# The down product of the second mixture of experts as one fp32 product

**Profiler page.** How to read it: one execution, slowest core, us unless ns; L and a number is a source line. 1 busy time by engine, 2 the same in 40 slices (tenths; PEclk the granted TensorE clock), 3 DMA queues, 4 the chain that set the end, 5 groups by cost and what they waited for, 6 DMA issues and landing times.

```text
span 1193.7 us, 18329 instructions
## 1 busy us (share of the span) xinstructions
PE 963.6 (81%) x5196; PEld 697.3 (58%) x5196; DVE 800.0 (67%) x2668; ACT 627.5 (53%) x1875; POOL 572.0 (48%) x629
## 2 busy tenths in 40 slices
PE   6440699994687988888888888888988888988887
PEld 6320488883464665666566556566655665655555
DVE  3526377663575886796688689769868877764445
ACT  2631366662243755665656566566565656654441
POOL 2477533334556347456454654645565453541220
PEclk9975699998798999898989899999899899997669
DMA  9799587662701001021102202101220200200000
GB/s 274 239 366 350 177 278 278 238 223 87 76 5 29 8 5 37 8 38 20 22 10 32 38 5 39 23 18 14 28 38 5 39 5 10 33 13 10 10 1 10
DMA packets 126520, 93.72 MB, mean 79 GB/s; under 512 B 77546, under 2 KB 105684, under 8 KB 121684
## 3 DMA queue, kind: packets, MB, share of 16 engines
q1 hardware_dynamic: 121268, 82.05, 25.3%
q0 software_dynamic: 4096, 8.40, 2.6%
q10 hardware_dynamic: 1056, 2.10, 0.6%
HBM read 59.46 MB, written 33.06 MB: 78 GB/s over the span
## 4 chain that ended last, share of the span: by engine, by line
PE 47%; DVE 20%; POOL 14%; issue 8%; ACT 8%; DMA 2%; SPq 0%; DVEq 0%; POOLq 0%; ACTq 0%
POOL xs_dram L526 5%; PE U L1154 5%; PE U L1155 5%; PE U L1158 5%; PE M L1367 4%; PE M L1361 4%; PE M L1394 4%; DVE xin L990 3%; ACT pr L781 3%; PE Y L1154 2%; PE U L1164 2%; PE M L1406 2%; PE Y L1158 2%; DVE h L1032 2%; PE Y L1155 2%
## 5 line engine op out<-in xcount | busy, mean ns | idle before, releaser
L589 POOL TENSOR_TENSOR h_lo<-h,h_hi 128x512 fp32r<-128x512 f32 x128 | 165.6, 1294 | 224.6 <-ACT h_hi L752 224.5
L781 ACT ACTIVATE pr<-M,nmax 128x128 f32<-128x128 f32 x512 | 181.0, 371 | 69.6 <-DVE nmax L1092 69.2
L1092 DVE CUSTOM_DVE_ANT_0 M<-M,mneg 128x128 f32<-128x128 f32 x512 | 132.7, 320 | 48.4 <-PE M L1361 47.5
L786 ACT ACTIVATE pT<-M 128x512 f32<-128x512 f32 x128 | 76.4, 597 | 132.5 <-PE M L1367 132.3
L1154 PE MATMUL U<-xn_hi,w_hi 128*128 128x512 f32 x256 | 130.9, 511 | 9.6 <-DVE h L1036 5.0
L1032 DVE SCALAR_TENSOR_TENSOR h<-h,U 128x512 f32<-128x512 f32 x128 | 87.5, 684 | 53.5 <-ACT h L746 53.1
L1367 PE MATMUL M<-ident,pr 128*128 128x128 f32 x512 | 93.9, 312 | 26.2 <-ACT pr L781 21.0
L1155 PE MATMUL U<-xn_hi,w_lo 128*128 128x512 f32 x256 | 111.1, 434 | 0.0
L1158 PE MATMUL U<-xn_lo,w_hi 128*128 128x512 f32 x256 | 110.3, 431 | 0.0
L752 ACT ACTIVATE h_hi<-h 128x512 fp32r<-128x512 f32 x128 | 81.8, 639 | 49.6 <-DVE h L1036 47.8
L781 ACT ACTIVATION_READ_ACCUMULATOR pr<-M,nmax 128x1 f32 x512 | 107.2, 209 | 0.0
(11 more groups left out here) (322 smaller groups left out, 2324.2 us busy)
## 6 DMA issues: line engine op xcount, KB each, us to landing
wt<-w_dram SPq DMA_DIRECT2D x23, 1024.0 KB, 4.8
w_dram<-wt SPq DMA_DIRECT2D x8, 1024.0 KB, 7.9
xs_dram<-xr SPq DMA_DIRECT2D x1, 5888.0 KB, 19.7
ys_dram<-acc SPq DMA_DIRECT2D x12, 256.0 KB, 2.2
key_stack<-k_dram SPq DMA_DIRECT2D x48, 64.0 KB
wt<-k_dram SPq DMA_DIRECT2D x48, 64.0 KB
ys_dram<-part SPq DMA_DIRECT2D x11, 256.0 KB, 2.2
pr<-in_L_xattn_W SPq DMA_DIRECT2D x8, 256.0 KB, 6.3
```

Of the source, the lines that this page charges most:

```text
L589: nc.gpsimd.tensor_tensor(h_lo[i % 4][:, :], h32[i % 3][:, :], h_hi[i % 4][:, :].bitcast(fp32), ALU.subtract).then_inc(lo_done, 1)
L781: done = nc.scalar.activation(pr[i % 2][:, c], bank[:, c], ACT.Exp, bias=nmax[i % 4][:, r:r + 1], scale=-1.0, accum_out=rsum[b % 2][:, HB ...
L786: nc.scalar.activation(pT[i % 2][:, :], bank[:, :], ACT.Copy).then_inc(emptied, 1)
L1092: ins = nc.vector.tensor_tensor_reduce(bank[:, c], bank[:, c], mneg[i // HB % 2][:, :], 1.0, BIG, ALU.add, ALU.min, nmax[i % 4][:, r:r + 1])
```

**Starting point.**

| | us |
|---|---|
| median of 3 runs | 1195.33 (1193.63 to 1198.79) |
| span of the profiled execution | 1193.7 |
| TensorE busy (matmul) | 963.6 (81%) |
| VectorE busy | 800.0 (67%) |
| ScalarE busy | 627.5 (53%) |
| GpSimd busy | 572.0 (48%) |

**Reference program.**

```python
x = x + tanh(g_xattn[0]) * moe8(layernorm(x), ctx)           # 8 experts, top 2 by ctx, relu
x = x + tanh(g_ffn[0])   * moe4(layernorm(x))                # 4 experts, all computed, top 2 weighed
x = x + tanh(g_xattn[1]) * attention(layernorm(x), ctx, mask)  # 16 heads of width 8
x = x + tanh(g_ffn[1])   * fp4_mlp(layernorm(x))             # 352 wide, quantised in blocks of 16

def moe4(x):                                                 # w1, w3: 4 x 128 x 512, w2: 4 x 512 x 128
    h = silu(einsum('td,edf->etf', x, w1)) * einsum('td,edf->etf', x, w3)
    return einsum('te,etd->td', gates, einsum('etf,efd->etd', h, w2))
```

**Modification.** The down product takes h32 and w2 as they are, in fp32, in one call of the matmul. The steps "hi" (ScalarE) and "lo" (GpSimd) are gone from the orders, w2 is loaded whole into w2_f after the other pieces, without the staging and the two splits, and the tanh that reuses an h32 buffer waits for the down product of three chunks earlier where it waited for that chunk's remainder. The times in the tables stay as they were for all other steps.

```diff
-        w2_hi, w2_lo = sb("w2_hi", [P, E1, F], fp32r), sb("w2_lo", [P, E1, F], fp32r)
+        w2_f = sb("w2_f", [P, E1, F])
...
-            pieces.append((w2[e].rearrange("(c p) n -> p c n", p=P), w2_hi[:, e, :], w2_lo[:, e, :]))
...
                     load_piece(2 * E0 + 4 + i)
+                elif 2 * E0 + 4 + i < NP + E1:
+                    e = 2 * E0 + 4 + i - NP
+                    sp.dma_start(w2_f[:, e, :].rearrange("p (c n) -> p c n", c=FC), w2[e].rearrange("(c p) n -> p c n", p=P)).then_inc(w2_loaded, 16)
...
-                elif what == "lo":
-
-                    pool.wait_ge(hi_done, i + 1)
-                    nc.gpsimd.tensor_tensor(h_lo[i % 4][:, :], h32[i % 3][:, :], h_hi[i % 4][:, :].bitcast(fp32), ALU.subtract).then_inc(lo_done, 1)
...
                     if i >= 3:
-                        act.wait_ge(lo_done, i - 2)
+                        act.wait_ge(down_done, i - 2)
                     nc.scalar.activation(h32[i % 3][:, :], U[0][:, :], ACT.Tanh, scale=0.5).then_inc(tanh_done, 1)
-                elif what == "hi":
-
-                    act.wait_ge(swiglu_done, i + 1)
-                    if i >= 4:
-                        act.wait_ge(down_done, i - 3)
-                    nc.scalar.activation(h_hi[i % 4][:, :], h32[i % 3][:, :], ACT.Copy).then_inc(hi_done, 1)
...
                 elif what == "down":
-                    pe.wait_ge(hi_done, i + 1)
+                    if i == 0:
+                        pe.wait_ge(w2_loaded, 16 * E1)
+                    pe.wait_ge(swiglu_done, i + 1)
...
-                    product(Y[:, :], w2_hi[:, e, cs], w2_lo[:, e, cs], h_hi[i % 4][:, :], h_lo[i % 4][:, :],
-                            start=(c == 0), stop=(c == FC - 1), lo_made=(lo_done, i + 1)).then_inc(down_done, 1)
+                    nc.tensor.matmul(Y[:, :], w2_f[:, e, cs], h32[i % 3][:, :], start=(c == 0), stop=(c == FC - 1)).then_inc(down_done, 1)
```

More of the change, by code:

```diff
@@ L49 @@
          "f_g": 184.32, "f_u": 184.68, "f_ht": 202.83, "f_dn": 210, "qs": 115, "rT": 143.5}
-ACT_AT = {"xnT": -21.52, "logits": -8.93, "tanh": -0.24, "hi": 4.82, "cbc": 13.22, "nxT": 109.82, "q": 110.57,
+ACT_AT = {"xnT": -21.52, "logits": -8.93, "tanh": -0.24, "cbc": 13.22, "nxT": 109.82, "q": 110.57,
           "exp": 120.17, "pt": 124.92, "f_xt": 184.23, "f_g": 185.55, "f_ht": 202.94, "qs": 116, "rT": 144}
@@ L55 @@
           "f_x2": 179.55, "f_gu": 187.21, "f_h0": 192.03, "f_h2": 196.04, "f_dn": 212.4, "qs": 116.6, "rs": 142.5, "mix2": -34.4}
-POOL_AT = {"gather": -81.52, "ln": -28.71, "logits": 3.52, "lo": 4.92, "acc": 31.22, "resid": 103.86, "a_ln": 105.86,
+POOL_AT = {"gather": -81.52, "ln": -28.71, "logits": 3.52, "acc": 31.22, "resid": 103.86, "a_ln": 105.86,
            "f_ln": 170.25, "f_x1": 179.75, "f_x3": 184.72, "f_h1": 192.91, "f_h3": 198.01}
@@ L60 @@
         "pair": ("f_xt", "f_dn", "f_ln", "f_x0", "f_x1", "f_x2", "f_x3", "f_h0", "f_h1", "f_h2", "f_h3", "store"),
-        "chunk": ("up", "down", "tanh", "hi", "gated", "swiglu", "lo"),
+        "chunk": ("up", "down", "tanh", "gated", "swiglu"),
         "expert": ("cbc", "combine", "acc"),
@@ L274, in flamingo_kernel @@
         staged, wsplit_hi, wsplit, w_stored = [sem(f"staged{i}") for i in range(4)], sem("wsplit_hi"), sem("wsplit"), [sem(f"w_stored{i}") for i in range(3)]
-        rw_split = sem("rw_split")
+        rw_split, w2_loaded = sem("rw_split"), sem("w2_loaded")
         attw_turned, attw_made, qk_turned, qk_made = sem("attw_turned"), sem("attw_made"), sem("qk_turned"), sem("qk_made")
@@ L290, in flamingo_kernel @@
         gate_done, upf_done, down_done = sem("gate_done"), sem("upf_done"), sem("down_done")
-        tanh_done, gated_done, swiglu_done, hi_done, lo_done = (sem(n) for n in ("tanh_done", "gated_done", "swiglu_done", "hi_done", "lo_done"))
+        tanh_done, gated_done, swiglu_done = (sem(n) for n in ("tanh_done", "gated_done", "swiglu_done"))
         combine_done, acc_added = sem("combine_done"), sem("acc_added")
```

**Effect.** Run time went down by 4.0%.

| | before | after |
|---|---|---|
| median of 4 runs, us | 1195.96 (1193.63 to 1198.79) | 1147.94 (1145.59 to 1152.02) |
| span of the profiled execution | 1193.7 | 1150.2 |
| GpSimd busy | 572.0 | 406.1 |
| ScalarE busy | 627.5 | 555.5 |
| VectorE busy | 800.0 | 763.3 |

The ratio is 0.9595, with a 95% interval of 0.9568 to 0.9623: 48 us less where the forecast had 7 us more. GpSimd and ScalarE lost the work that the diff takes away. VectorE lost 37 us, though only four small splits (2.8 us) were taken from it.

What follows compares the result with a forecast made beforehand. The prediction took TensorE, busy about 86% of the time in the second mixture, as what the others mostly wait for. It summed 1195 + 17 (dearer product) - 10 (dropped steps) = 1202 us, between 1184 and 1215.

Steps and rivals of the forecast that it cites:

- Neither is waited for directly: Second mixture: TensorE does not wait directly for ScalarE's 128 copies or GpSimd's 128 subtractions; dropping both gives 10 us back.
- The two waits that the prediction priced: TensorE's waits for GpSimd's quantised tile (25.5 us, 8 us counted back) and for the exponentials (21.0 us, 2 us back).
- The time that the prediction gave ScalarE's copy: ScalarE's 128 copies of 639 ns sit ahead of the exponentials TensorE waits for; 2 us counted back there.
- The product's price: One fp32 product (0.86 us) for three rounded (0.69 us): TensorE 0.17 us more per chunk, 22 us over 128, 17 counted.
- TensorE is the engine that the others mostly wait for: Second mixture: TensorE is busy 82.56 of a group's 96 us, against 72.40 for VectorE, so the others mostly wait for it.
- The splits of w2: First mixture: dropping w2's splits is worth nothing, as TensorE is busy 143.22 of 145 us there.
- The other side: GpSimd's wait vanishes whole (25 us), half the exponentials' too, product costs 22 us: about 1182 us; faster by over 0.5%: 0.27.

**Why the prediction was wrong.**

**The main cause.** The kernel became 48 us faster because GpSimd's subtraction was dropped, 128 instructions of 1294 ns that held up VectorE's instructions beside them. Put back alone into the changed kernel, the subtraction made it 1208.5 us; taken alone from the kernel before (with the remainder left out of the product), it made that 1141.5 us. It was its work, not its waits or its place in the dependences: with all waits and 4 columns of work the kernel took 1145 us, with 512 columns on tiles of its own that nobody read 1192 us. And it was long instructions, not GpSimd's being occupied: with as much GpSimd time in instructions of 4 columns and 200 ns the kernel took 1156 us. In four pieces of 128 columns each it took 1177 us, so length counts, but it was not separated from the number of columns. VectorE's busy time tells the cases apart: 757 to 767 us in eight kernels at 1137 to 1156 us without the long subtraction, 778 us with the four pieces, 790 to 808 us in the six kernels at 1192 to 1208 us with it. (Two more, in which VectorE had taken over rounding steps of GpSimd, had 773 and 780 us.)

**How 41 of the 48 us came about.** Over seven groups TensorE was without work 31 us less, half of it in waits for VectorE's results (40 to 25 us), and busy 10 us less although its product was dearer. The second part goes with the clock: with the same three rounded matmuls it was busy 579 us in the kernel before and 561 us in that kernel without the subtraction, at a mean clock of 0.92 and 0.94.

**What a hold looks like.** In the kernel before, four VectorE instructions of 337 ns at best took 5.30 us beside GpSimd's subtraction and its neighbours, and ended 0.15 us after the last of them; with GpSimd quiet the four took 1.12 us. The Trainium skill, SBUF — State Buffer, section "SBUF: two separate sides", says that VectorE and GpSimd share a pair of ports: a GpSimd instruction, or a VectorE instruction that runs in a two-port mode or has two inputs in SBUF, holds it for its whole length if it starts first, and the other fully blocks. The trace agrees: a 226 ns copy took 1.23 us, to the end of the subtraction that had begun 0.12 us before it. The four instructions above have two inputs in SBUF; in which mode the copy ran, no trace shows.

**The failed step: "Neither is waited for directly", so the dropped steps are worth 10 us.** The subtraction alone was worth 54 us in the kernel before (1196.0 without the change, 1141.5 us without the subtraction). The prediction looked for GpSimd's price in TensorE's named waits (0.2 us for the remainder, 25.5 us for the quantised tile). A hold is no wait in the profile: it stands as busy time of the instruction that is held, and reaches TensorE as a wait for whatever VectorE makes next. It was in the trace before, in the table of instructions as a VectorE operation on 16 columns that took 886 ns, and in the timeline. The two waits that the prediction priced fell by 9.4 and 6.2 us where it had counted 8 and 2 us; the holds also shortened the waits that it did not price, so that TensorE's idle time over seven groups fell by 31 us. The time that the prediction gave ScalarE's copy, at most 2 us, was no error worth naming: put back alone the copy left the time at 1150 us.

**The product's price (17 us at the end): right on TensorE, about two to three times too high at the end.** 0.86 us for the fp32 product was measured as forecast, and TensorE was busy 17 us more in seven groups than with three rounded matmuls. Of the 17 us counted for the kernel's end only about 6 came: 1147.9 against 1141.6 us (by the ratios, 0.9595 - 0.9531 of 1196 us, 8 us with some 6 us to either side). Beside the subtraction no price of the dearer product shows: with copy and subtraction both put back around it, the kernel took 1193.8 us against 1196.0 before. Two rounded matmuls in the place of three gained nothing (1149 us), as TensorE then waited longer (82 us in seven groups instead of 67) and at a lower clock (0.93 instead of 0.96).

**"TensorE is the engine that the others mostly wait for"** lay behind both errors. 86% busy was not a bound: 17 us more or 9 us less of busy TensorE in seven groups moved the kernel by 6 and 7 us, the second upwards, while 27 to 45 us more on VectorE, 77% busy, went with 44 to 60 us. In the fixed order of steps, VectorE stands between TensorE's results and its next operands. That this order turns VectorE's delay into the kernel's is argued from the waits and the chain; no run changed VectorE's time alone.

**The splits of w2** were forecast to be worth nothing, as they lie in the first mixture. The traces bear that out: the first combined product of the eight groups comes at 327.4 us with the splits and at 328.0 us without them. The splits alone were not tried.

**The other side** was named, at 1182 us, but with the right engine for the wrong reason: GpSimd's own steps coming earlier. With GpSimd kept as busy by short instructions the kernel took 8 us more (some 9 us to either side), so that is about all there is to it.

**What to carry to other kernels.**

Before pricing work on GpSimd by who waits for it, look in the table of instructions for VectorE operations that take several times their shortest time, and in the timeline for GpSimd instructions that end with them. Do not price a step by one row of waits: its effect may be spread over all rows of the engine beside it. Here taking long GpSimd instructions away was worth a third of their own time (44 to 60 us of 137 to 167 us) although nothing waited for them. Moving them to VectorE must be tried step by step: of three such moves one gained about 10 us, one lost 25 us and one lost 11 us within the noise, and the one that gained gave nothing while the subtraction was still there.

**What the runs showed of the hardware that was not expected.**

- A GpSimd instruction of 4 columns took about 200 ns and one of 128 columns 401 ns, so four pieces of 128 take more time on GpSimd (1.60 us) than one of 512 on the same tiles (1.04 us), and still hold VectorE up less: 1176.6 against 1191.9 us.
- The length of a GpSimd subtraction of 512 columns differed with its operands: 1.04 us as the difference of a tile with itself, 1.28 us where it read two tiles (medians).
- TensorE's granted clock went only roughly with its idle time: over seven groups it was 0.92 to 0.94 in the kernels with 82 to 94 us without work, and 0.94 to 0.98 in those with 59 to 78 us. Where waits went away, TensorE's busy time shrank too: by 10 us in this change with more work in it, by 18 us for the same matmuls when only the subtraction was taken from the kernel before.
- The addition of 512 columns on VectorE ranged from 0.69 to 1.83 us in one kernel, the one that had it moved there from GpSimd.
